# Half of G made inside the step loop, and the adapter sums split by VectorE

## What was changed

- The prologue makes G of 8 of the 16 heads and the adapter product of group 0 only. The A rows are gathered in two batches of four, ahead of the pick of B; the small tables are built before the first chunk. The session weights are loaded at its end and split and stored in the loop's first steps.
- The chunks of groups 1 to 7 stand in the loop, two in each of the first two steps and one in each of the next 24, ahead of the first half of the down product. Sums have a buffer for each parity of the group.
- G of heads 8 to 15 is made in the second quarter of the loop, one head in every fourth step: TensorE multiplies into TY, VectorE copies it out, GpSimd splits and stores it.
- VectorE splits every group's sum; a group is stored in 3 transfers in place of 12, and loaded in 3 in place of 1. G of a head is loaded in 3 transfers in place of 4, with the copies made by a broadcast.
- TensorE's register loads (`load_adapters`) move from before the mixer products to behind them.

```diff
-AHEAD = 2
+AHEAD = 1
+EARLY = 8
+LATE = H - EARLY
-BXS = 16 * 3 * GB
+BXS = 16 * 3
+def chunks_of(i, k):
+    if isinstance(i, int) and i == 0 and k < 2:
+        return [(1, 2 * k), (1, 2 * k + 1)]
+    g, c = (2 * i + 1, k + 2) if k < 2 else (2 * i + 2, k - 2) if k < 6 else (2 * i + 3, k - 6)
+    return [] if isinstance(i, int) and g >= NG else [(g, c)]
 def step_loop(engine, body, tail):
+    quarter = LAST // NQ
...
+    with engine.Fori(quarter, 2 * quarter) as i:
         for k in range(UNROLL):
-            body(i, k, None)
+            body(i, k, [], 2 * i + (k // HQ - 2 * quarter) if k % HQ == 1 else None)
...
 def stage0_order(chunk, select, weights):
+    chunk(0, 0)
+    weights(0)
+    chunk(0, 1)
+    weights(1)
+    chunk(0, 2)
+    chunk(0, 3)
+    if select:
+        select(0)
+    for pair in range(2, EARLY // 2):
+        weights(pair)
...
+        def store_bx(eng, g, stored):
+            for x in range(3):
+                eng.dma_start(bx_dram[g, x, :, :].rearrange("r (b t) -> b r t", b=GB), bxp[:, x, :]).then_inc(stored, 16)
...
+            def late_g(e):                                    # GpSimd
+                pool.wait_ge(s_lge, e + 1)
+                wait(pool, s_lgst, 16 * e)
+                nc.gpsimd.tensor_copy(lgpart[:, 0, :], lgrest[:]).then_inc(s_lgm, 1)
...
+                nc.gpsimd.tensor_tensor(lgpart[:, 2, :], lgrest[:], lgpart[:, 1, :], ALU.subtract).then_inc(s_lgs, 1)
+                pool.wait_ge(s_lgs, e + 1)
+                pool.dma_start(g_dram[EARLY + e, :, :, :, :].rearrange("x r a m -> (r a) x m"), lgpart[:]).then_inc(s_lgst, 16)
+                if e + 2 < LATE:
+                    gather_late_a(e + 2)
...
+            pool.wait_ge(s_perm, 16)
+            gather_a(0)
             pool.wait_ge(s_bid, 32)
             pool.wait_ge(s_bld, 16)
             pick_b(0, ad_i[0:1, :])
+            gather_a(1)
...
             def step(i, k, chunks, late):                     # TensorE
...
+                if chunks or late is not None:
+                    if ty:
+                        wait(pe, s_ye, UNROLL * ty[0] + ty[1] + CREDIT)
+                    for g, c in chunks:
+                        bx_chunk(g, c, chunk_parity(k))
+                if late is not None:
+                    turn = k // HQ
+                    pe.wait_ge(s_lup[turn], 16 * (i - LAST // NQ + 1))
+                    pe.wait_ge(s_lar[turn], 16 * (i - LAST // NQ + 1))
+                    nc.tensor.matmul(TY, larow[:, turn, :], lup[:, turn, :], start=True, stop=True).then_inc(s_lg, 1)
                 if dn:
                     down_half(0)
                 if now:
                     hidden(i, k, 1)
-                if group is not None:
-                    if ty:
-                        wait(pe, s_ye, UNROLL * ty[0] + ty[1] + CREDIT)
-                    bx_chunk(group, k % HQ, (k // HQ + AHEAD) % 2)
                 if dn:
                     down_half(1)
                 if now:
                     if ty:
                         turn_y()
-                    if k % HQ == HQ // 2:
-                        load_adapters(2 * i + (k // HQ + 1), 1 - k // HQ)
                     if m1:
                         mixer_hidden()
                     if m2:
                         mixer_out()
+                    if k % HQ == HQ // 2:
+                        load_adapters(2 * i + (k // HQ + 1), 1 - k // HQ)
...
             def step(i, k, chunks, late):                     # VectorE
+                if isinstance(i, int) and (i, k) == (0, 1):
+                    split_w()
+                for g, c in chunks:
+                    bx_add(g, c, chunk_parity(k))
+                if late is not None:
+                    dve.wait_ge(s_lg, late + 1)
+                    wait(dve, s_lgs, late)
+                    v.tensor_copy(lgrest[:], TY).then_inc(s_lge, 1)
+                extra = bool(chunks) or late is not None
-                if now and group is not None:
+                if now and extra:
                     dve.wait_ge(s_gl, 2 * s + 2)
                     low(k % 2, 1, s_gs)
-                if group is not None:
-                    bx_add(group, k % HQ)
...
+                if chunks and chunks[-1][1] == HQ - 1:
+                    bx_parts(chunks[-1][0], chunk_parity(k))
```

More of the change, by code:

```diff
@@ L80, in earlier, with chunk_parity @@
     return i2, k2
+def chunks_of(i, k):
[3 more added lines that the diff above has]
+    return [] if isinstance(i, int) and g >= NG else [(g, c)]
+def chunk_parity(k):
+    return 0 if 2 <= k < 6 else 1
 def step_loop(engine, body, tail):
+    quarter = LAST // NQ
     for k in range(UNROLL):
-        body(0, k, k // HQ + AHEAD)
-    with engine.Fori(1, (NG - AHEAD) // 2) as i:
+        body(0, k, chunks_of(0, k), None)
+    with engine.Fori(1, quarter - 1) as i:
         for k in range(UNROLL):
-            body(i, k, 2 * i + (k // HQ + AHEAD))
-    with engine.Fori((NG - AHEAD) // 2, LAST) as i:
+            body(i, k, chunks_of(i, k), None)
+    for k in range(UNROLL):
+        body(quarter - 1, k, chunks_of(quarter - 1, k), None)
+    with engine.Fori(quarter, 2 * quarter) as i:
         for k in range(UNROLL):
-            body(i, k, None)
+            body(i, k, [], 2 * i + (k // HQ - 2 * quarter) if k % HQ == 1 else None)
+    with engine.Fori(2 * quarter, LAST) as i:
+        for k in range(UNROLL):
+            body(i, k, [], None)
     for k in range(tail):
-        body(LAST, k, None)
+        body(LAST, k, [], None)
 def stage0_order(chunk, select, weights):
[L101 to L107, removed]
+    chunk(0, 0)
[8 more added lines that the diff above has]
+        weights(pair)
 def wait(engine, sem, count):
@@ L170, in build @@
         s_bpk = [sem(f"b_picked{n}") for n in range(2)]
-        s_apg = sem("a_rows_loaded")
+        s_apg = [sem(f"a_rows_loaded{n}") for n in range(2)]
+        s_pri = sem("perm_row_loaded")
+        s_wraw = sem("w_loaded")
+        s_whi = sem("w_high")
+        s_lup = [sem(f"late_up_loaded{n}") for n in range(2)]
+        s_lar = [sem(f"late_a_rows_loaded{n}") for n in range(2)]
+        s_lg = sem("late_g_product")
+        s_lge = sem("late_g_copied")
+        s_lgm = sem("late_g_middle")
+        s_lgs = sem("late_g_split")
+        s_lgst = sem("late_g_stored")
         s_acol = sem("a_tiles_picked")
@@ L244, in build @@
         draw = sb(stc, "draw", [P, HQ, MT * P], F32)
+        lup = sb(stc, "late_up", [P, 2, M], F32)
+        larow = sb(stc, "late_a_rows", [P, 2, P], F32)
+        lgrest = sb(stc, "late_g_rest", [P, M], F32)
+        lgpart = sb(stc, "late_g_parts", [P, 3, M], BF16)
         stc.close()
@@ L303, in build @@
         st2.close()
-        y_raw = [raw_a[:, n, :] for n in range(6)] + [raw_b[:, n, :] for n in range(2)]
+        y_raw = [raw_a[:, n, :] for n in range(5)] + [raw_b[:, n, :] for n in range(3)]
         s_ph2 = sem("stage1_done")
@@ L329, in build, with chunk_bank @@
         s_os = [sem(f"out_stored{n}") for n in range(4)]
+        def chunk_bank(g, c):
+            return YP if isinstance(g, int) and g <= AHEAD and c % 2 else TY
         block = top.enter_context(nc.Block())
-        SMALL = 16 * 10
+        SMALL = 16 * 8
         def valid(x, first, last):
@@ L429, in load_down @@
                              down[:, q * HQ * MT * P:(q + 1) * HQ * MT * P]).then_inc(s_draw, 16)
[L431 to L438, removed]
+            load_chunk(0, 0)
+            load_up(0)
+            load_up(1)
+            for c in range(1, HQ):
+                load_chunk(0, c)
+            load_down(0, draw0)
+            for n in range(2, EARLY // 2):
+                load_up(n)
             def load_bx(g, par, free, stored):
@@ L446, in load_bx @@
                 wait(sp, s_u, free)
-                sp.dma_start(bxw[:, par, :],
-                             bx_dram[bass.ds(g, 1), :, :].rearrange("o p m -> (o p) m")).then_inc(s_bld1[par], 16)
-            for q in range(NQ):
[L451 to L473, removed]
-                if q == 0:
[L475 to L489, removed]
@@ new lines, in load_bx, with load_g @@
+                for copy in range(2):
+                    sp.dma_start(bxw[copy * 3 * R:(copy + 1) * 3 * R, par, :],
+                                 bx_dram[bass.ds(g, 1), :, 0:R, :].rearrange("o x r t -> (o x) r t")).then_inc(s_bld1[par], 16)
+                sp.dma_start(bxw[6 * R:KG, par, :],
+                             bx_dram[bass.ds(g, 1), 0, 0:R, :].rearrange("o r t -> (o r) t")).then_inc(s_bld1[par], 16)
+            def load_g(h):
+                if h < EARLY:
+                    sp.wait_ge(s_gst[h // 2 % 2], 48 * (h // 4 + 1))
+                else:
+                    sp.wait_ge(s_lgst, 16 * (h - EARLY + 1))
+                for part in range(2):
+                    sp.dma_start(gw[part * 3 * R:(part + 1) * 3 * R, h % HQ, :, :].rearrange("p a m -> p (a m)"),
+                                 g_dram[h, part:part + 1, :, :, :].rearrange("o r a m -> o r (a m)")
```

(169 more changed lines are left out.)

151 lines of the change are left out of this document (49 added, 102 removed).

## What the kernel has to compute

```python
Bx = einsum('bni,bri->bnr', x, B[adapter])        # adapter product, rank 16
t  = einsum('bnr,bor->bno', Bx, A[adapter])[:, :, perm]
t  = gelu(einsum('bhd,hdm->bhm', t.reshape(-1, 16, 128), up))     # 16 heads, m = 512
x  = x + einsum('bhm,hmd->bhd', t, down).reshape(...)[:, :, unperm]
h  = gelu(einsum('bct,bch->bht', x * cmask, W_sess[session]) + b_sess[session])
y  = (einsum('bht,hs->bst', h, W2) + b2) * tmask
out = x + einsum('bsk,nk->bsn', y, dequantized 6-bit weight) + bias
```

## The kernel as it stood

| | |
|---|---|
| median of 3 runs | 2028.86 us (2027.76 to 2036.33) |
| profiled execution's own time | 2028.25 us |
| its span | 2026.3 us |
| TensorE matmul (PE) busy | 1857.7 us, 92% |
| VectorE (DVE) busy | 1440.1 us, 71% |
| ScalarE (ACT) busy | 1357.8 us, 67% |
| GpSimd (POOL) busy | 761.9 us, 38% |
| bytes moved, mean rate | 397.12 MB, 196 GB/s |

### One profiled run, no edit

One profiled execution on the slowest core, in us unless ns is written; L12 is line 12 of the kernel. 1 busy time (PEld: TensorE's weight loads), 2 busy tenths in 40 slices (PEclk: granted clock), 3 DMA queues, 4 the chain that ended last, 5 costly groups with the idle time before them and its releaser, 6 DMA issues. The chain is left out here.

```text
span 2026.3 us, 37800 instructions
## 1 busy us (share of the span) xinstructions
PE 1857.7 (92%) x10784; PEld 1481.1 (73%) x10785; DVE 1440.1 (71%) x2064; ACT 1357.8 (67%) x1835; POOL 761.9 (38%) x813
## 2 busy tenths in 40 slices
PE   2458878999999999999999979999999999999996
PEld 1146656778888788877888758777888788878885
DVE  3445555788888888888888767988377836783677
ACT  1145556888888888888888745656565656566654
POOL 4227654575555656465546257201010100010001
PEclk9779999999999999999999989999999999999998
DMA  7976665674457545485445388768466845774675
GB/s 242 329 221 208 206 209 180 170 197 140 138 171 203 151 151 155 151 216 160 131 140 181 97 290 293 224 206 294 125 191 223 274 131 185 235 257 147 188 234 193
DMA packets 228985, 397.12 MB, mean 196 GB/s; under 512 B 26497, under 2 KB 104705, under 8 KB 226306
## 3 DMA queue, kind: packets, MB, share of 16 engines
q1 hardware_dynamic: 102000, 198.38, 32.1%
q0 software_dynamic: 48384, 152.87, 22.9%
q10 hardware_dynamic: 78482, 44.48, 7.6%
HBM read 285.52 MB, written 110.12 MB: 195 GB/s over the span
## 5 line engine op out<-in xcount | busy, mean ns | idle before, releaser
L932 PE MATMUL psum<-yh,qf 128*128 128x512 f32 x1792 | 701.0, 391 | 20.7 <-DVE yl L1409 12.4
L934 PE MATMUL psum<-yl,qf 128*128 128x512 f32 x1792 | 698.6, 390 | 0.0
L932 PEld LDWEIGHTS psum<-yh,qf 128*128 128x128 f32 x1792 | 337.2, 188 | 98.9 <-issue 13.8
L934 PEld LDWEIGHTS psum<-yl,qf 128*128 128x128 f32 x1792 | 337.2, 188 | 68.7
L814 PE MATMUL psum<-act_h,dwt 128*128 128x512 f32 x1024 | 345.3, 418 | 3.1 <-DVE act_l L1291 3.1
L1291 DVE TENSOR_TENSOR act_l<-act_raw,act_h 128x1024 fp32r<-128x1024 f32 x256 | 317.8, 1241 | 25.3 <-ACT act_raw L1001 25.3
L720 POOL DMA_DIRECT2D out<-out_rows x128 | 69.2, 540 | 667.1 <-DVE out_rows L1454 656.6
L1104 ACT ACTIVATE qf<-qi 128x1024 fp32r<-128x1024 int8 x160 | 171.5, 1072 | 179.5 <-PE psum L934 144.9
L999 ACT ACTIVATE act_h<-psum 128x1024 fp32r<-128x1024 f32 x256 | 265.0, 1035 | 17.6 <-PE psum L793 17.4
L1001 ACT ACTIVATE act_raw<-psum 128x1024 f32<-128x1024 f32 x256 | 266.8, 1042 | 0.0
L1306 DVE SCALAR_TENSOR_TENSOR y_masked<-permrow_f,time_f,y_biased 128x512 f32<-128x512 f32 (+1 forms) x128 | 98.7, 771 | 211.0 <-ACT y_biased L1045 211.0
(11 more groups left out here) (108 smaller groups left out, 2869.8 us busy)
## 6 DMA issues: line engine op xcount, KB each, us to landing
y_raw_a<-y_rows SPq DMA_DIRECT2D x288, 256.0 KB, 4.4
xch<-xT SPq DMA_DIRECT2D x64, 512.0 KB, 4.9
x1r<-x_rows SPq DMA_DIRECT2D x128, 256.0 KB, 4.8
out<-out_rows POOLq DMA_DIRECT2D x128, 256.0 KB, 4.4
y_rows<-y_turned ACTq DMA_DIRECT2D x120, 256.0 KB, 2.6
y_raw_b<-y_rows SPq DMA_DIRECT2D x96, 256.0 KB, 4.7
gw<-g_parts SPq DMA_DIRECT2D x48, 256.0 KB, 4.6
g_parts<-gpart ACTq DMA_DIRECT2D x24, 256.0 KB, 4.7
```

The costliest lines, as they stand in the source:

```text
L932: nc.tensor.matmul(psum[:, n, :], qf[:, x % QF, n * P:(n + 1) * P], yh[:, x % 4, :], start=first_mm, stop=False, skip_group_check=True)
L934: mm = nc.tensor.matmul(psum[:, n, :], qf[:, x % QF, n * P:(n + 1) * P], yl[:, x % 4, :], start=False, stop=kk == HK - 1, skip_group_check ...
```

## On the chip

Change in run time: +5.3%.

The changed kernel takes 2138.56 us (median of 4 runs, 2130.01 to 2141.4) where the kernel before takes 2028.46 (median of 4): a ratio of 1.0526, 95% interval 1.0487 to 1.0566. It is 110 us slower.

A forecast was written before the change was run, and what follows sets the result against it. The prediction took the prologue as bound by transfers and plain loop steps as filling TensorE. It summed 2029 - 47 - 20 + 13 + 9 + 4 = 1988 us, said 1984 for transfers freed early, range 1963 to 2006.

The forecast's parts named there:

- The prologue ends near 70 us, minus 47: Prologue: about 14 MB of transfers leave it and its chain halves to four pairs, so the loop starts 47 us earlier.
- The sum leaves TensorE's way, minus 20 with the register loads: Loop steps with an adapter piece: TensorE's 17.0 us wait for VectorE's sum goes, register loads move back; together minus 20 us.
- The first steps pay 13 us for x and 4 for the session weights: Loop start: four more pieces and the wait for their x, plus 13 us; session weights' split and load wait, plus 4.
- Eight late products, 9 us: Loop: eight late products of G, two thirds of a microsecond to one each, with their seams, add 9 us.
- The way to slower: Loop starts at 95 us and starves, sum still blocks TensorE, late G stalls for PSUM: 2042 us; chance of slower 0.05.

## Review

### Why the prediction was wrong

The forecast was 1984 us, 45 us faster than the kernel before; the changed kernel takes 2138.6, 110 us slower. Two steps failed. The form in which G is loaded stood in no term of the sum, and it is the main cause of the 110 us: changed by itself it gives 91 of them back. And the terms that did stand there come to about nothing together where they were to give 41 us: with the loads put back the changed kernel takes 2027.4 us, which is 21 us above the range of 1963 to 2006.

- **The main cause was not in the sum at all.** The change loads G of a head by two transfers of 48 rows with three copies as the outermost dimension, and one of 16 rows. I read that line as "3 transfers in place of 4" and priced it at nothing. With only G's load changed, to seven transfers of 16 rows, the changed kernel takes 2047.2 us: 91 us less. With G loaded in the four transfers of the kernel before, and the rows of the adapter product loaded in seven small transfers in place of three (from here on "the loads as before"), it takes 2027.4 us: 111 us less, which is the whole loss; which of the two loads the last 20 us belong to was not tried. The broadcast load alone, put into the kernel before, costs 127 us in its one run. A load keeps fewer than three 8 KB packets in flight in place of 7.8, at 70 to 90 GB/s; the first use of x in the loop waits 34.5 us, and at the three quarter boundaries, where the loads of four heads are issued over 48 us in place of 24, TensorE waits 69.4 us. The waiters don't read G: the one at the start waits for x, and behind the others stands ScalarE, which waits up to 15.4 us for a store of y. The Trainium skill states the rule in "DMA: Bandwidth & Descriptors", section "Rules for kernel authors": a leading zero-stride broadcast of c copies confines a transfer to at most c engines. The traces agree: c is three here, and 2.65 packets were in flight.
- **The prologue ends near 70 us, minus 47.** Right in kind, a little small. The loop's first product starts at 76.05 us after the change and at 63.6 with the loads as before, from 117.64: 54 us less. The sum took 14 MB out of the prologue; the traces have 33.6 MB ahead of the loop in the kernel before and 16.7 MB with the loads as before.
- **The sum leaves TensorE's way, minus 20 with the register loads.** Right in the steps that it named: steps 8 to 25 take 19.6 us less with the loads as before (200.3 to 180.7), although two more of them hold a piece. The move of piece and sum alone, in the kernel before, takes 25.7 us from those steps. But it gives 11.6 us back in steps 0 to 7, and the kernel with it alone takes 2023.0 us in place of 2028.8, 6 us less. The forecast counted the waits that go and not what a piece ahead of the down product delays: the second half of the hidden product, its activation, and with it the next step's hidden product, for which TensorE now waits 6.7 us in six waits in place of 2.7 in one. The move of the register loads was not run by itself.
- **The first steps pay 13 us for x and 4 for the session weights.** Too low by half. With the loads as before, steps 0 to 7 take 92.0 us against 55.2: 36.8 us for 17. The move of the piece takes 11.6 us of that by itself in the kernel before. Chunks of x, a megabyte each, come due at two in each of the first two steps, behind G's loads in the sync queue, and TensorE waits 19.3 us for x between 60 and 165 us, 8.9 of them for the first. How much belongs to the weights' split was not tried.
- **Eight late products, 9 us.** Measured: a step with one takes 9.3 us in place of 7.4, so 15 us, and the second quarter is 18.0 us longer with the loads as before. TensorE's own time is 1.0 us for two matmuls; the rest is the turn of y, which waits for VectorE's copy out of the shared bank, 7.8 us in eight waits with the loads as before.
- **Left out: the first quarter's end.** Steps 26 to 31 take 58.8 us against 44.7, with the loads as before. One wait of 6.7 us behind a store of y is in it, while the second quarter's G and the first late operands are loaded; that these loads meet there is argued from the order of the issues and was not tried.
- **The way to slower.** It was priced at 2042 us by a start at 95 us, starved first steps, the sum still in TensorE's way and late stalls. The starved steps and the stalls exist, but they only cancel the gain, with the loads as before: -54.5 + 36.8 - 19.6 + 14.1 + 18.0 + 2.8 + 0.1 = -2.3 us over the loop. The 110 us came on top, from the form of the loads, and G's load alone accounts for 91 of them.

### What to carry to other kernels

Read each changed transfer for its shape, not for the number of transfers. The size of the outermost dimension made the difference here: with three copies outermost fewer than three wide packets were in flight, with 32 rows outermost 7.8. A low DMA share while the engines wait for transfers of other data was the sign of it here. And work moved out of a prologue comes due in the first steps of the loop: price what those steps must take in, at the rate of the transfers, before the gain is counted.

### What the runs showed of the hardware

- A transfer on few engines slows others that have no part in it. The store of y takes 2.6 us from issue to landing in the kernel before (median; 6.3 us for the four stores between 392 and 425 us, while G is loaded); in the changed kernel it held its buffer for some 20 us while G was loading.
- G loaded in seven transfers of 16 rows was slower than in three of 32 and one of 16, for the same bytes. At the first quarter's end a 16-row transfer of 128 KB took 9.9 us to land in the median; in the other form a 32-row transfer of 256 KB took 5.1 us (the load of the adapter rows differed as well), and 4.2 us in the kernel before at the second. With the 16-row form the DMA view from 366 to 412 us has the engines full up to 402 us and often no more than 110 to 150 GB/s:

```profile
DMA  9999999989999999999899999997982034000007
GB/s 114 114 121 112 220 444 135 150 114 121 120 346 410 328 150 139 239 164 160 146 360 413 180 175 206 176 200 170 305 343 110 26 93 135 0 0 0 14 0 213
...
gw<-g_parts SPq DMA_DIRECT2D x23, 128.0 KB, 9.9
```

  The cause of that difference was not found.
- While TensorE waited, its granted clock fell: 0.54 of full speed from 50 to 100 us and 0.65 from 100 to 150 us in the changed kernel, so the work after a wait ran partly at the lower of the two levels. The first hidden product after a wait takes 1.16 to 1.19 us, where the same eight matmuls take 0.62 us in full flow.
